# Score products side by side in pairs of PSUM banks, a second VectorE pass over the scores, and separate spare rows for empty tiles

### What does this kernel compute?

```python
# x: [32, 128, 512], ctx: [32, 128, 512], itok: [32, 128]; all float32
def xattn(q, kv, seg_id, ...):            # H=16 heads, HD=128, latent 128, rotary part R=64
    kv_c = kv @ W_kvc                     # [b, 128, 128]
    q_c = q @ W_dq
    q_nope, q_rope = (q_c @ W_uq), rope(q_c @ W_qr)
    k_nope, v = (kv_c @ W_uk), (kv_c @ W_uv)
    k_rope = rope(kv_c @ W_kr)
    scores = (q_nope . k_nope + q_rope . k_rope) / sqrt(HD + R)      # [b, h, 128, 128]
    good = (k_ids <= seg_id) & (k_ids >= seg_id - 8)
    attn = softmax(where(good, scores, -1e30))
    return (attn @ v) @ W_o

x = x + xattn(layernorm(x), ctx, itok, ...)
xf = layernorm(x)                         # 4096 tokens
top2, idx = top_k(xf @ w_gate, 2)         # 8 experts
for each token and each of its 2 experts e, weighted by softmax(top2):
    y += (silu(xf @ wi_0[e]) * (xf @ wi_1[e])) @ wo[e]
x = x + y
```

### What was edited?

Scores of a quarter now lie in two banks, and only two such slots exist. The scaled latents are kept as [high | low], so one matmul of 256 columns writes q_high by k_high and q_high by k_low side by side; a third one of 128 columns adds q_low by k_high to the high columns. VectorE makes two passes, one over each half of the columns. In a group, the first normalisation goes from VectorE to GpSimd, and the layer norm's statistics for the next group stand later in VectorE's order. In the expert phase an empty tile writes to one of two sets of spare rows, by its s, and no longer sets `t_new`; one transposition of tokens stands later in TensorE's order. The initialisation of spare rows is larger and stands after GpSimd's first rotary work.

```diff
+        slots = [top.enter_context(nc.psum_tensor(f"scores{k}", [P, HQ, 2, L], F32)) for k in range(2)]
+        ps = [slots[k // 2][:, 2 * (k % 2):2 * (k % 2) + 2].rearrange("p h a k -> p (h a k)") for k in range(4)]
...
-        kvT_hi = sb("kvT_hi", [P, GT], F32R)
-        kvT_lo = sb("kvT_lo", [P, GT], F32R)
+        kvT_2 = sb("kvT_2", [P, GB, 2, L], F32R)
...
-            def scores(g, s, c):
+            def scores(u, r, g, s, c):
                 if s == 0:
                     for i in (2 * c, 2 * c + 1):
                         k, n = U_BODY.earlier(f"qa{i}", g)
                         pe.wait_ge(drained[k], n)
-                else:
-                    pe.wait_ge(masked, g * (GB * NQ) + (c + 1))
+                pe.wait_ge(masked, g * (GB * NQ) + (s * NQ + c + 1))
                 tok = slice(s * L, (s + 1) * L)
-                o = S_BANK[c]
-                for j in range(HQ):
+                o = slots[c % 2]
+                for j in (0, 2):
                     h = c * HQ + j
-                    oj = o[:, j * L:(j + 1) * L]
-                    if j % 2 == 0:
-                        two = o[:, j * L:(j + 2) * L]
-                        r_hi, r_lo = qr_hi[:, h // 2, tok], qr_lo[:, h // 2, tok]
-                        three(two, r_hi, r_lo, flat(kz_hi[:, s]), flat(kz_lo[:, s]), True, False)
-                    ins = three(oj, q_abs[c][:, 0, j, tok], q_abs[c][:, 1, j, tok], kvT_hi[:, tok], kvT_lo[:, tok],
-                                False, True)
+                    for k in (j, j + 1):
+                        pe.matmul(flat(o[:, k]), q_abs[c][:, 0, k, tok], flat(kvT_2[:, s]), start=(k == j), stop=False,
+                                  skip_group_check=True)
+                    r_hi, r_lo = qr_hi[:, h // 2, tok], qr_lo[:, h // 2, tok]
+                    three(o[:, j:j + 2, 0, :], r_hi, r_lo, kz_hi[:, s], kz_lo[:, s], False, False)
+                    for k in (j, j + 1):
+                        ins = pe.matmul(o[:, k, 0, :], q_abs[c][:, 1, k, tok], kvT_2[:, s, 0, :], start=False,
+                                        stop=True, skip_group_check=True)
                 ins.then_inc(score_ready, 1)
...
             def row_max(g, s, c):
...
-                dve.scalar_tensor_tensor(out=probs[:, hs, :], in0=S_BANK[c][:, :].rearrange("p (h k) -> p h k", h=HQ),
+                dve.scalar_tensor_tensor(out=probs[:, hs, :], in0=slots[c % 2][:, :, 1, :],
                                          scalar=rstd1[:, bass.ds(g * GB + s, 1)],
                                          in1=outside[s][:, :].unsqueeze(1).to_broadcast([P, HQ, L]),
+                                         op0=ALU.mult, op1=ALU.add).then_inc(low_added, 1)
+                dve.wait_ge(low_added, n)
+                dve.scalar_tensor_tensor(out=probs[:, hs, :], in0=slots[c % 2][:, :, 0, :],
+                                         scalar=rstd1[:, bass.ds(g * GB + s, 1)], in1=probs[:, hs, :],
                                          op0=ALU.mult, op1=ALU.add).then_inc(masked, 1)
-                dve.wait_ge(masked, n)
+                dve.wait_ge(masked, n + 2)
                 dve.tensor_reduce(negmax[:, hs], probs[:, hs, :], AX_X, ALU.max, negate=True).then_inc(max_done, 1)
...
@@ VectorE's group
                 row_max(g, 0, 0)
                 row_max(g, 0, 1)
-                normalise(g, 0, 0)
+                invert(g, 0, 0)
                 row_max(g, 0, 2)
                 invert(g, 0, 1)
+                quarters(hs, u, r, "pt00")
                 row_max(g, 0, 3)
-                quarters(hs, u, r, "pt00")
-                if more:
-                    stats_in(g + 1)
...
                 normalise(g, 1, 0)
                 if more:
                     rows_low(hs, r)
+                    stats_in(g + 1)
...
@@ the map of tiles, on VectorE
-            chain(dve.tensor_tensor(t_new[:, :], t_new[:, :], t_end[:, :], ALU.max))
...
-            dve.tensor_scalar(t_map[:, 2:3], t_map[:, 2:3], float(PADCOL), None, ALU.min).then_inc(map_made, 1)
+            dve.tensor_scalar(t_map[:, 2:3], t_map[:, 2:3], cst[:, C_EMPTY:C_EMPTY + 1], None, ALU.min).then_inc(map_made, 1)
...
@@ GpSimd's group
+                normalise(g, 0)
                 normalise(g, 1)
                 normalise(g, 2)
+                normalise(g, 3)
                 if more:
                     rstd_in(g + 1)
-                normalise(g, 3)
```

More of the change, by code:

```diff
@@ L45 @@
 T = B * L
-ROWS = T + P
+SPARE = 3 * P
+ROWS = T + SPARE
 SLOTS = T // P
@@ L59 @@
 PADCOL = E * SLOTS
-C_ID, C_COS, C_SIN, C_KPOS, C_TOK, C_IOTA8, C_PAD, C_TILE, C_LANDED, C_END = (int(n) for n in np.cumsum(
-    [0, P, R, R, L + LOOKBACK, 4, 8, 1, 1, 1]))
+C_ID, C_COS, C_SIN, C_KPOS, C_TOK, C_IOTA8, C_PAD, C_TILE, C_LANDED, C_EMPTY, C_END = (int(n) for n in np.cumsum(
+    [0, P, R, R, L + LOOKBACK, 4, 8, 3, 1, 1, 1]))
 assert AHEAD <= P
@@ L81, in constant_table @@
     t[:, C_IOTA8:C_IOTA8 + E] = np.arange(E)
-    t[:, C_PAD] = T + p
+    t[:, C_PAD:C_PAD + 3] = T + p[:, None] + np.array([0, P, 2 * P])
+    t[:, C_EMPTY] = PADCOL + p % 2
     t[:, C_TILE] = p
@@ L181, in maker @@
             return sb
-        ps = [top.enter_context(nc.psum_tensor(f"bank{k}", [P, 512], F32)) for k in range(8)]
-        S_BANK, WO_BANK = ps[0:4], ps[4]
+        slots = [top.enter_context(nc.psum_tensor(f"scores{k}", [P, HQ, 2, L], F32)) for k in range(2)]
+        ps = [slots[k // 2][:, 2 * (k % 2):2 * (k % 2) + 2].rearrange("p h a k -> p (h a k)") for k in range(4)]
+        ps += [top.enter_context(nc.psum_tensor(f"bank{k}", [P, 512], F32)) for k in range(4, 8)]
+        WO_BANK = ps[4]
         sb = maker(top)
@@ L317, in xattn_moe_program @@
         sb = maker(top)
-        listed = sb("listed", [P, PADCOL + 1, 2], I32)
+        listed = sb("listed", [P, PADCOL + 2, 2], I32)
         cnt_i = sb("cnt_i", [P, E], I32)
@@ L382, in xattn_moe_program @@
         score_ready = sem("score_ready")
+        low_added = sem("low_added")
         masked = sem("masked")
@@ L464, in normalised @@
         def normalised(g, s, c):
-            if s == 0 and c:
-                return norm_pool, g * (NQ - 1) + c
-            return norm_done, g * (NQ + 1) + (1 + s + s * c)
+            if s == 0:
+                return norm_pool, g * NQ + (c + 1)
+            return norm_done, g * NQ + (c + 1)
         def half_of_wi(e, half):
@@ L827, in group @@
             def group(u, r, g, more):
[L829 to L832, removed]
+                scores(u, r, g, 0, 0)
+                scores(u, r, g, 0, 1)
+                scores(u, r, g, 0, 2)
+                scores(u, r, g, 0, 3)
                 probs_turn(u, r, g, 0, 0)
-                scores(g, 1, 0)
+                scores(u, r, g, 1, 0)
                 probs_turn(u, r, g, 0, 1)
                 sums(u, r, 0, 0)
-                scores(g, 1, 1)
+                scores(u, r, g, 1, 1)
                 probs_turn(u, r, g, 0, 2)
@@ L841, in group @@
                 probs_turn(u, r, g, 0, 3)
-                scores(g, 1, 2)
+                scores(u, r, g, 1, 2)
                 sums(u, r, 0, 2)
@@ L848, in group @@
                 project(u, r, g, 0, 2)
-                scores(g, 1, 3)
+                scores(u, r, g, 1, 3)
                 probs_turn(u, r, g, 1, 0)
@@ L977, in turn_tokens, with up @@
                 ins.then_inc(xt_full[s], 1)
-            def up(i, wait_weights):
+            def up(i, wait_weights, between=None):
                 ex = [tile_expert(pe, i * 2 + s) for s in range(2)]
@@ L992, in up @@
                     ins.then_inc(h_full[s], 1)
+                    if s == 0 and between:
+                        between()
             def down(n):
@@ L1012, in pair @@
             def pair(i, k, wait_weights, first=False):
-                up(i, wait_weights)
+                up(i, wait_weights, (lambda: turn_tokens(1, 1, 0)) if first else None)
                 for s in range(2):
@@ L1031, in _ @@
             idle_products(5, 2)
-            turn_tokens(1, 1, 0)
             for i in range(E - EARLY + 1):
@@ L1103, in latents @@
                 act.activation(kvT[:, :], o[:, 0:GT], ACT.Copy)
-                act.activation(kvT_hi[:, :], o[:, 0:GT], ACT.Copy, scale=SCALE).then_inc(hi_done, 1)
+                act.activation(kvT_2[:, :, 0, :], o[:, 0:GT].rearrange("p (s t) -> p s t", s=GB), ACT.Copy,
+                               scale=SCALE).then_inc(hi_done, 1)
             def keys_turned(u, r):
@@ L1423, in latents_low @@
                 dve.wait_ge(hi_done, hs.done("kv", r))
-                scaled_low(kvT_lo[:, :], o[:, 0:GT], kvT_hi[:, :]).then_inc(drained[bank_of(u, "kv")], 1)
+                scaled_low(kvT_2[:, :, 1, :], o[:, 0:GT].rearrange("p (s t) -> p s t", s=GB), kvT_2[:, :, 0, :]).then_inc(drained[bank_of(u, "kv")], 1)
             def keys_turned_low(hs, u, r):
@@ L1525, in constants @@
                 dve.nop(nofuse=True).then_inc(mask_ready, 2)
+                dve.nop(nofuse=True).then_inc(masked, 2)
```

(26 more changed lines are left out.)

### What does the profiler show before the change?

One profiled execution on the slowest core, in us unless ns is written; L12 is line 12 of the kernel. 1 busy time (PEld: TensorE's weight loads), 2 busy tenths in 40 slices (PEclk: granted clock), 3 DMA queues, 4 the chain that ended last, 5 costly groups with the idle time before them and its releaser, 6 DMA issues.

```text
span 1623.0 us, 32794 instructions
## 1 busy us (share of the span) xinstructions
PE 1564.2 (96%) x9689; PEld 1356.9 (84%) x9690; DVE 1158.2 (71%) x2413; ACT 752.6 (46%) x2001; POOL 514.7 (32%) x656
## 2 busy tenths in 40 slices
PE   8999999999999999999999999999996999999993
PEld 5889898898989898898989898988974888888882
DVE  7867777776877777776877777777763866666663
ACT  4645353535535353535535453535442544444441
POOL 2212112121212111221212111221203677777773
PEclk9999999999999999999999999999997999999997
DMA  9111111011111111011111011010305766666664
GB/s 326 34 49 55 39 39 52 32 45 40 38 45 58 34 44 52 32 45 39 39 45 58 32 45 52 32 45 19 111 27 165 192 117 110 113 108 109 103 112 69
DMA packets 71467, 113.74 MB, mean 70 GB/s; under 512 B 8336, under 2 KB 34192, under 8 KB 71440
## 3 DMA queue, kind: packets, MB, share of 16 engines
q0 software_dynamic: 18928, 39.66, 14.0%
q1 hardware_dynamic: 52512, 73.75, 13.5%
HBM read 76.89 MB, written 36.50 MB: 70 GB/s over the span
## 4 chain that ended last, share of the span: by engine, by line
PE 79%; DMA 6%; issue 4%; DVE 3%; POOL 3%; POOLq 3%; ACT 2%; DVEq 0%; SPq 0%; ACTq 0%
PE bank L633 21%; PE bank L634 21%; PE bank L635 21%; DMA rows_out<-ysb,ids 4%; PE bank L767 4%; PE bank L811 2%; PE bank L698 1%; PE bank L697 1%; PE bank L686 1%; PE bank L976 1%; POOLq L1915 1%; PE bank L802 1%; PE bank L677 1%; POOL idg L1916 1%; PE bank L676 1%
## 5 line engine op out<-in xcount | busy, mean ns | idle before, releaser
L1046 ACT ACTIVATE tT_hi<-bank 128x512 fp32r<-128x512 f32 x256 | 152.3, 595 | 228.1 <-PE bank L767 167.1
L1062 ACT ACTIVATE probs<-probs,negmax 128x128 f32<-128x128 f32 x512 | 199.0, 391 | 96.2 <-DVE negmax L1327 94.6
L1859 POOL TENSOR_TENSOR rotc<-rotc,rots 128x256 f32<-128x256 f32 x64 | 47.1, 736 | 577.6 <-DVE rots L1372 577.6
L1287 DVE TENSOR_TENSOR tT_lo<-bank,tT_hi 128x512 fp32r<-128x512 f32 x256 | 173.7, 685 | 48.9 <-ACT tT_hi L1046 46.5
L633 PE MATMUL bank<-Bo_hi,tT_hi 128*128 128x512 f32 x512 | 204.8, 400 | 0.2 <-DVE tT_lo L1287 0.2
L634 PE MATMUL bank<-Bo_lo,tT_hi 128*128 128x512 f32 x512 | 202.3, 395 | 0.0
L635 PE MATMUL bank<-Bo_hi,tT_lo 128*128 128x512 f32 x512 | 201.9, 394 | 0.0
L634 PE MATMUL bank<-kvT_lo,q_abs 128*128 128x128 f32 x512 | 141.4, 276 | 0.0
L635 PE MATMUL bank<-kvT_hi,q_abs 128*128 128x128 f32 x512 | 140.6, 275 | 0.0
L1953 POOL DMA_INDIRECT rows_out<-ysb,ids x72 | 119.3, 1656 | 65.5 <-issue 29.8
L1871 POOL DMA_INDIRECT lists<-entry,slot x64 | 63.5, 992 | 219.8 <-DVE tokid L1518 190.9
(11 more groups left out here) (247 smaller groups left out, 4506.8 us busy)
## 6 DMA issues: line engine op xcount, KB each, us to landing
xn<-x_t SPq DMA_DIRECT2D x16, 512.0 KB, 3.5
xin<-x SPq DMA_DIRECT2D x16, 512.0 KB, 4.3
x<-x SPq DMA_DIRECT2D x32, 256.0 KB, 2.7
rows_out<-x SPq DMA_DIRECT2D x32, 256.0 KB, 2.0
xn_rows<-xn SPq DMA_DIRECT2D x32, 256.0 KB, 2.0
wi<-L_ffn_wi SPq DMA_DIRECT2D x16, 512.0 KB, 4.6
xn<-ctx SPq DMA_DIRECT2D x15, 512.0 KB, 3.5
up_r<-W_up SPq DMA_DIRECT2D x4, 1024.0 KB, 13.5
```

Of the source, the lines that this page charges most:

```text
L1046: act.activation(dst, o[:, n0:n1], ACT.Copy).then_inc(hi_done, 1)
L1062: ins = act.activation(probs[:, h, :], probs[:, h, :], ACT.Exp, bias=negmax[:, h:h + 1], accum_out=rowsum[:, h:h + 1])
L1287: ins = dve.tensor_tensor(dst, o[p0:p1, n0:n1], hi_part.bitcast(F32), ALU.subtract)
L1859: pool.tensor_tensor(c_[:, :, 0:h], c_[:, :, 0:h], s_[:, :, h:R], ALU.subtract).then_inc(rot_done, 1)
```

### How long did it take before?

| | before |
|---|---|
| median of three runs | 1623.59 us (1623.28 to 1623.67) |
| the profiled execution's own time | 1624.73 us |
| its span in the trace | 1623.0 us |
| busy over the span: PE, PEld, DVE, ACT, POOL | 96%, 84%, 71%, 46%, 32% |
| chain of waits, by engine | PE 79%, DMA 6%, issue 4%, DVE 3%, POOL 3% |
| one attention group, 867.3 to 940.7 us | PE 72.81, DVE 54.73, ACT 34.51, POOL 15.28 us busy of 73.40 |
| its first 15 us, 867.3 to 882.3 us | PE 15.00, DVE 13.40, ACT 9.31, POOL 7.10 us busy |
| the last 23 us, 1600 to 1623 us | PE 0.57, DVE 0.88, POOL 5.00 us busy |

### What did the forecast say?

Attention was taken as bound by TensorE, busy 72.81 of a group's 73.40 us. From 1623.6 us, 3 us less in attention and 10 us less at the end gave 1611 us, range 1590 to 1632 us.

### What happened to the run time?

The edit cost 1.0% of the run time.

The changed kernel takes 1639.88 us (median of five runs, 1634.70 to 1646.58), the kernel before 1623.67 us: ratio 1.0102, 95% interval 1.0065 to 1.0139, so it is slower by 16 us. Its runs spread over 12 us, where four of the five of before lie within 2 us. The fifth of before took 2596.21 us, for a reason that nothing on record shows, and is left out of the ratio. The profiled execution took 1644.45 us, with a span of 1642.7 us.

What follows compares the result with a forecast made beforehand.

Steps and rivals of the forecast that it cites:

- The score products get cheaper: Attention on TensorE: seven score matmuls a pair of heads instead of nine, 0.2 us less on each of 256 pairs, 51 us.
- Little of that gain survives: Attention: nearly all of the 51 us eaten; the second pass adds 0.78 us on VectorE to each of 128 quarters.
- Attention ends 0 to 0.3 us shorter in a group: Attention groups: 0 to 0.3 us less each, 3 us in all, after waits take most of the score gain.
- a wait for the rotary product on VectorE: In attention, near 905 us: absorbs the last of the 0.4 us gains that later score quarters each make.
- The tail: After TensorE's end: with two spare-row sets, output additions overlap in pairs and the kernel ends near 1605, 10 us less.
- The case that the prediction named for the other side: Attention: VectorE's longer passes hold TensorE up another 1.3 us in each of 16 groups, 21 us; 1634 us; slower 0.19.

### Why was the prediction wrong?

The forecast was 1611 us (1590 to 1632), faster; the kernel took 1639.9 us. The main cause is an alternating chain of VectorE and ScalarE in the first half of each attention group, which the second pass over the scores and the new place of the layer norm's statistics lengthened together. TensorE arrives at the last projection of the first row 1.36 us earlier than before and then waits 2.6 us (2.35 us of it idle by the trace) for a low part from VectorE. With VectorE's first pass alone left out, the kernel took 1580.3 us in the place of 1639.9 us. With the pass kept and the statistics alone moved out of the chain it took 1610.0 us, and a group 73.2 us where the kernel before takes 73.4.

Point by point:

- **The score products get cheaper: right.** The prediction took 0.2 us off each pair of heads, from the start-to-start distances. Measured: 1.03 us before, 0.82 us after. TensorE's busy time shows less of it (17 us in all), since matmuls overlap and the stretches at half clock add to it. The price of a product is read from the distance to the next start (0.11 us for 128 columns, 0.12 us for 256), not from its duration (0.28 us in both cases). The Trainium skill, page "TensorE: Matmul & The Clock Gate", section "LDWEIGHTS (loading the stationary operand)", says that a weight load takes time by its columns alone; its formula gives an estimate of 107 ns for 128 of them. The traces agree: where products of 128 columns follow each other, each with a weight load of its own, the loads start 0.11 us apart.

- **Little of that gain survives: right in direction, wrong in place.** The prediction lost it at the very start of a group, behind GpSimd's normalisation and the two slots. That part went better than feared: GpSimd's normalisation takes 1.04 us, the first transposition starts 0.38 us earlier than before and the third 0.55 us earlier, not 0.5 us later. The slots, each held until VectorE's second pass, cost 0.9 us of TensorE waiting in a group, which its shorter products cover.

- **Attention ends 0 to 0.3 us shorter in a group: this is the step that failed.** Following the group, the prediction found that a wait for the rotary product on VectorE would eat the last 0.4 us. Its sum has no term for a wait at the last projection of the first row, and it never prices the new place of the statistics. There VectorE and ScalarE alternate: each row maximum is 0.78 us longer, the statistics (1.5 us) now stand before the second one of the second row, and ScalarE takes the high parts of the queries and of the last sums only after the exponentials of the third quarter of that row, as it did before. The low part that TensorE needs is ready 3.6 us later in a group than before, although both engines have idle time: 1.5 us by the statistics, 1.6 us by two longer row maxima, and 0.5 us from earlier in the group. The projection starts 1.2 us later. A full group takes 74.7 instead of 73.4 us: about 20 us in fifteen groups. Taking that one low part earlier moved the wait to the next low part (73.7 us a group), so the chain as a whole was late, not one item of it.

- **The granted clock: not in the prediction at all.** Half clock (1.2 GHz) came with the wait in 7 of the 15 full groups, at 1.2 to 1.5 us each: about 10 us more in the profiled execution. With the wait filled by ten useless products every other product of a group started when it does in a full-clock group of the changed kernel, no group showed half clock, and the kernel took 1631.2 us, spread 0.7 us in the place of 12. The Trainium skill, page "TensorE: Matmul & The Clock Gate", section "What's actually happening", says that the clock is gated by how busy TensorE has recently been; by that rule the filled wait should keep the clock, and the run agrees.

- **The tail: right, somewhat undersized.** The prediction gave 10 us for letting empty tiles' additions overlap. Measured: 22.5 us from TensorE's last product to the end before, 10.4 us after, 12.1 us less. With that part alone on the kernel before, the time after the last product was 10.3 us too, and the total 9.2 us lower, since the larger initialisation of spare rows delayed the start.

- **The case that the prediction named for the other side was the one that came.** In it VectorE's longer passes hold TensorE up by another 1.3 us in each group, for 1634 us in all. A full group at full clock did grow by 1.36 us. That the size fits is partly luck: it is a wait of 2.6 us less an arrival 1.36 us earlier, and of the 3.6 us by which the low part is late, 1.5 us come from the statistics and not from longer passes. What the case lacked is the clock, about 10 us more.

The predicted 13 us of gain became 16 us of loss: the tail gave 12, the groups took 31 of the span (20 by the wait, about 10 by the clock, and 1.2 us in one group by a wait for the first normalisation, which the change gave to GpSimd), and the small differences elsewhere cancel within a microsecond. In that one group GpSimd was still issuing DMAs for the token lists until 1046.68 us when the normalisation could have begun, at about 1045.4. These DMAs come 1.4 us late in the same group of the kernel before too, where VectorE did this normalisation and TensorE did not wait; why they are late there stays open.

### What carries over to other kernels?

When work moves from a full engine to one that is 71% busy, do not price it by the idle share. Follow the chain that passes between that engine and its partner, in program order on both, up to the next point where the full engine needs it; here VectorE had 18.7 us idle in a group before the change, and 0.78 us more in each quarter still cost time. Put work that nobody in the chain needs behind it: the statistics, moved and not removed, were worth 30 us, some 9 of them by the clock. And when a change opens a wait of some microseconds on TensorE, price the clock after it as well as the wait.

### What did the runs show of the hardware that was not expected?

- With 2.35 us of idle TensorE once in 75 us the granted clock fell to half in 7 of 15 groups, and with the wait filled by products in none. In another order of the same work the idle time was 1.5 us, and half clock began 1.4 to 1.9 us after it in 10 of 15 groups; with the statistics moved it was 0.85 us, and no full group showed half clock. So the length of this one wait does not decide it alone. The same wait in the same place was followed by half clock in one group and by full clock in the next, which is how one kernel's runs came to spread over 12 us.
- At half clock the 512-column products started 0.43 us apart instead of 0.23 us.
- GpSimd multiplied a 128x512 block in 1.04 us, where VectorE took 0.69 us.
- 1 MB more of zeros stored during the first loads went with the first activations arriving 3 us later at ScalarE (13.87 us instead of 10.85); with the same zeros stored later, they arrived at 9.15 us.
